# Selection rounds with immediate units, and one of three counts on ScalarE

### What is the reference?

```python
T = b * s                                   # 8192
C = int(T * F_C / E)                        # 1024
flat_x = hidden_states.reshape(T, d)
logits = flat_x @ gate_w.T
scores = jax.nn.softmax(logits, axis=-1).T
topk_weight, topk_idx = jax.lax.top_k(scores, C)
xg = flat_x[topk_idx]
g = jnp.einsum('ecd,eid->eci', xg, Wg)
u = jnp.einsum('ecd,eid->eci', xg, Wu)
h = jax.nn.gelu(g, approximate=False) * u
eo = jnp.einsum('eci,edi->ecd', h, Wd)
eo = eo * topk_weight[..., None]
flat_out = jnp.zeros_like(flat_x).at[topk_idx.reshape(-1)].add(eo.reshape(-1, d))
out = flat_out.reshape(b, s, d)
sg = hidden_states @ Sg.T
su = hidden_states @ Su.T
shared = jax.nn.gelu(sg, approximate=False) * su @ Sd.T
return out + shared
```

### What was edited?

The rounds are written out in place of loops, so that each round's unit is a constant of the instruction and the `unit` tile goes. VectorE counts two candidates instead of three. ScalarE counts the third with a sign and a row sum over the 1,024 scores; candidates are moved down by one half, so that the sign is never of zero, and a second small ScalarE instruction turns the sum of signs into a count. TensorE's `count` now waits for both engines. The base of the next candidates (`place`) is written to PSUM instead of SBUF, from a table of constants. ScalarE's loop over the shared blocks is also written out, with `third_count` at fixed places in it.

```diff
+NTOP, NREST = 7, 8
+UNITS = [float(4 ** n) for n in (*reversed(range(NTOP)), *reversed(range(NREST)))]
...
+    c[:, C_QUART:C_END] = np.outer(UNITS, np.arange(4) / 4).reshape(1, -1)
...
-        cand, cand_next, times = (sb(n, [P, 4]) for n in ("cand", "cand_next", "times"))
-        unit = sb("unit", [P, 2, 4])
+        signs = sb("signs", [P, 1])
+        cand, times = (sb(n, [P, 4]) for n in ("cand", "times"))
...
+        place = psYT[:, 0:4]
...
+            def third_count(n):
+
+                wait(act, s_tot, n - 1)
+                if n == NTOP + 1:
+                    act.sem_inc(s_below, 1)
+                    return
+                act.wait_ge(s_cand, n)
+                act.wait_ge(s_top, 1 if n <= NTOP else 2)
+                act.activation(sel[:, :], (top if n <= NTOP else rest)[:, :], ACT.Sign, bias=cand[:, 3:4], scale=-1.0,
+                               accum_out=signs[:, :]).then_inc(s_signs, 1)
+                act.wait_ge(s_signs, n - int(n > NTOP))
+                act.activation(cnt[:, 2:3], signs[:, :], ACT.Copy, bias=CAP / 2.0, scale=-0.5).then_inc(s_below, 1)
+
-            def shared(i, par):
+            def shared(i, par, counts=(None, None, None)):
                 b, q = i - 1, 1 - par
+
+                def between(n):
+                    if counts[n] is not None:
+                        third_count(counts[n])
+
                 if live(i):
                     for c in range(SC):
                         wait(act, s_sgps, i * SC + c + 1)
                         wait(act, s_hs, (i - 1) * SC + c + 1)
                         act.activation(sgg[:, c], psSG[c][:, :], ACT.Gelu).then_inc(s_sgg, 1)
+                        between(c)
                         wait(act, s_sups, i * SC + c + 1)
                         act.activation(suc[:, c], psSU[c][:, :], ACT.Copy).then_inc(s_suc, 1)
...
+                between(2)
                 if live(b):
                     wait(act, s_sops, b + 1)
...
-            sweep(act, shared, 1)
+            shared(0, 0, (None, None, 1))
+            shared(1, 1, (None, 2, None))
+            for j in range(1, 5):
+                shared(j * 2, 0, (j * 3, None, j * 3 + 1))
+                shared(j * 2 + 1, 1, (None, j * 3 + 2, None))
+            shared(10, 0, (NCOUNT - 1, None, NCOUNT))
+            for i in range(11, NB + 1):
+                shared(i, i % 2)
...
-            def round_of(bits, n, par):
-
-                q, again = 1 - par, int(bits is rest)
+            def round_of(bits, n):
+
+                again, unit = int(bits is rest), UNITS[n - 1]
                 dve.wait_ge(s_cand, n + again)
-                for m in range(3):
-                    last = dve.tensor_scalar((junk, gtm, eqm)[m][:, :], bits[:, :], cand[:, m + 1:m + 2], None, ALU.is_ge, ALU.add,
+                for m in range(2):
+                    last = dve.tensor_scalar((junk, gtm)[m][:, :], bits[:, :], cand[:, m + 1:m + 2], None, ALU.is_ge, ALU.add,
                                              accum_out=cnt[:, m:m + 1])
                 last.then_inc(s_cnt, 1)
-                dve.tensor_scalar(unit[:, q, :], unit[:, par, :], 0.25, None, ALU.mult).then_inc(s_bit, 1)
-                dve.wait_ge(s_bit, n + 1 + again)
-                dve.scalar_tensor_tensor(cand_next[:, :], times[:, :], unit[:, q, 0:1], cand[:, 0:1].broadcast_to([P, 4]),
-                                         ALU.mult, ALU.add).then_inc(s_next, 1)
+                quarters = cst[:, C_QUART + 4 * (n - 1):C_QUART + 4 * n]
+                dve.tensor_scalar(place, quarters, cand[:, 0:1], 1.0 / unit, ALU.add, ALU.mult).then_inc(s_next, 1)
                 dve.wait_ge(s_tot, n + again)
                 dve.tensor_scalar(ge[:, :], psTOT[:, 0:3], quota[:, :], None, ALU.is_ge, ALU.add, accum_out=step[:, :]).then_inc(s_step, 1)
                 dve.wait_ge(s_next, n)
                 dve.wait_ge(s_step, n)
-                dve.scalar_tensor_tensor(cand[:, :], unit[:, par, :], step[:, :], cand_next[:, :], ALU.mult, ALU.add).then_inc(s_cand, 1)
-
-            round_of(top, 1, 0)
-            round_of(top, 2, 1)
-            with dve.Fori(1, NTOP // 2) as j:
-                round_of(top, j * 2 + 1, 0)
-                round_of(top, j * 2 + 2, 1)
-            round_of(top, NTOP, 0)
+                dve.tensor_scalar(cand[:, :], place, step[:, :], unit, ALU.add, ALU.mult).then_inc(s_cand, 1)
+
+            for n in range(1, NTOP + 1):
+                round_of(top, n)
...
             def count(n):
 
                 wait(pe, s_cnt, n)
+                wait(pe, s_below, n)
                 pe.matmul(psTOT[:, 0:3], same_expert, cnt[:, :], start=True, stop=True).then_inc(s_tot, 1)
```

More of the change, by code:

```diff
@@ L51 @@
 FG = 4
-C_IDENT, C_HEAD, C_SAME, C_PREF, C_UPPER, C_DIFF, C_SEL2, C_SLOT, C_BLK, C_END = np.cumsum(
-    [0, P, P, P, P, P, P, HEADS, ST, E]).tolist()
+NTOP, NREST = 7, 8
+UNITS = [float(4 ** n) for n in (*reversed(range(NTOP)), *reversed(range(NREST)))]
+C_IDENT, C_HEAD, C_SAME, C_PREF, C_UPPER, C_DIFF, C_SEL2, C_SLOT, C_BLK, C_QUART, C_END = np.cumsum(
+    [0, P, P, P, P, P, P, HEADS, ST, E, 4 * len(UNITS)]).tolist()
 def constants():
@@ L300, in program @@
         s_accst = [sem(f"s_accst{n}") for n in range(2)]
-        s_sT, s_SE, s_cnt, s_tot, s_step, s_thr, s_cand, s_bit, s_top, s_quota, s_next = (
-            sem(n) for n in ("s_sT", "s_SE", "s_cnt", "s_tot", "s_step", "s_thr", "s_cand", "s_bit", "s_top", "s_quota", "s_next"))
+        s_sT, s_SE, s_cnt, s_tot, s_step, s_thr, s_cand, s_top, s_quota, s_next = (
+            sem(n) for n in ("s_sT", "s_SE", "s_cnt", "s_tot", "s_step", "s_thr", "s_cand", "s_top", "s_quota", "s_next"))
+        s_signs, s_below = sem("s_signs"), sem("s_below")
         s_pick, s_pickps = sem("s_pick"), sem("s_pickps")
@@ L319, in program @@
         NPOOL0, NDVE0 = 10, 4
-        NTOP, NREST = 7, 8
         SOFT = 5
@@ L788, in _ @@
             halves = SE[:, :].bitcast(U16).rearrange("p (n h) -> p n h", h=2)
-            top_unit, rest_unit = float(4 ** (NTOP - 1)), float(4 ** (NREST - 1))
-            dve.memset(unit[:, 0, :], top_unit).then_inc(s_bit, 1)
             dve.memset(quota[:, :], float(CAP)).then_inc(s_quota, 1)
             dve.wait_ge(s_pool0, NPOOL0)
-            dve.tensor_scalar(cand[:, :], times[:, :], top_unit, None, ALU.mult).then_inc(s_cand, 1)
+            dve.tensor_scalar(cand[:, :], times[:, :], UNITS[0], -0.5, ALU.mult, ALU.add).then_inc(s_cand, 1)
             dve.wait_ge(s_SE, 1)
             dve.tensor_copy(top[:, :], halves[:, :, 1]).then_inc(s_top, 1)
-            dve.wait_ge(s_bit, 1)
             dve.wait_ge(s_quota, 1)
             dve.wait_ge(s_top, 1)
-            def round_of(bits, n, par):
-                q, again = 1 - par, int(bits is rest)
+            def round_of(bits, n):
+                again, unit = int(bits is rest), UNITS[n - 1]
                 dve.wait_ge(s_cand, n + again)
-                for m in range(3):
-                    last = dve.tensor_scalar((junk, gtm, eqm)[m][:, :], bits[:, :], cand[:, m + 1:m + 2], None, ALU.is_ge, ALU.add,
+                for m in range(2):
+                    last = dve.tensor_scalar((junk, gtm)[m][:, :], bits[:, :], cand[:, m + 1:m + 2], None, ALU.is_ge, ALU.add,
                                              accum_out=cnt[:, m:m + 1])
                 last.then_inc(s_cnt, 1)
-                dve.tensor_scalar(unit[:, q, :], unit[:, par, :], 0.25, None, ALU.mult).then_inc(s_bit, 1)
-                dve.wait_ge(s_bit, n + 1 + again)
-                dve.scalar_tensor_tensor(cand_next[:, :], times[:, :], unit[:, q, 0:1], cand[:, 0:1].broadcast_to([P, 4]),
-                                         ALU.mult, ALU.add).then_inc(s_next, 1)
+                quarters = cst[:, C_QUART + 4 * (n - 1):C_QUART + 4 * n]
+                dve.tensor_scalar(place, quarters, cand[:, 0:1], 1.0 / unit, ALU.add, ALU.mult).then_inc(s_next, 1)
                 dve.wait_ge(s_tot, n + again)
@@ L815, in round_of @@
                 dve.wait_ge(s_step, n)
-                dve.scalar_tensor_tensor(cand[:, :], unit[:, par, :], step[:, :], cand_next[:, :], ALU.mult, ALU.add).then_inc(s_cand, 1)
-            round_of(top, 1, 0)
-            round_of(top, 2, 1)
-            with dve.Fori(1, NTOP // 2) as j:
-                round_of(top, j * 2 + 1, 0)
-                round_of(top, j * 2 + 2, 1)
-            round_of(top, NTOP, 0)
+                dve.tensor_scalar(cand[:, :], place, step[:, :], unit, ALU.add, ALU.mult).then_inc(s_cand, 1)
+            for n in range(1, NTOP + 1):
+                round_of(top, n)
             dve.wait_ge(s_cand, NTOP + 1)
-            dve.tensor_copy(thrf[:, :], cand[:, 0:1]).then_inc(s_thr, 1)
+            dve.tensor_scalar(thrf[:, :], cand[:, 0:1], 0.5, None, ALU.add).then_inc(s_thr, 1)
             dve.wait_ge(s_thr, 1)
@@ L829, in _ @@
             dve.tensor_scalar(thr_top[:, :], thrf[:, :], float(2 ** 16), None, ALU.mult).then_inc(s_thr, 1)
```

(7 more changed lines are left out.)

### What did one profiled run look like?

One profiled execution on the slowest core, in us unless ns is written; L12 is line 12 of the kernel. 1 busy time (PEld: TensorE's weight loads), 2 busy tenths in 40 slices (PEclk: granted clock), 3 DMA queues, 4 the chain that ended last, 5 costly groups with the idle time before them and its releaser, 6 DMA issues. The chain is left out here.

```text
span 696.5 us, 10863 instructions
## 1 busy us (share of the span) xinstructions
PE 564.7 (81%) x3464; PEld 459.7 (66%) x3464; DVE 473.7 (68%) x1164; ACT 266.1 (38%) x477; POOL 403.4 (58%) x394
## 2 busy tenths in 40 slices
PE   5999999995778777799999999999999999991000
PEld 4788888863445454578888877889877888881000
DVE  2888889985999998555555565554565555655295
ACT  3455555545234333433333234323333233330065
POOL 1223333323345456775777777777777777867374
PEclk9999999996899999989999999999999999996555
DMA  6133332313996554732443233443239635883774
GB/s 205 47 92 90 90 88 78 79 58 111 155 248 193 168 167 152 210 90 82 133 129 127 77 120 124 129 129 125 74 116 335 191 99 146 194 204 28 149 200 151
DMA packets 137947, 93.75 MB, mean 135 GB/s; under 512 B 23858, under 2 KB 126386, under 8 KB 137908
## 3 DMA queue, kind: packets, MB, share of 16 engines
q1 hardware_dynamic: 125456, 70.10, 36.1%
q0 software_dynamic: 12160, 23.09, 12.5%
q10 hardware_dynamic: 292, 0.07, 0.1%
HBM read 54.43 MB, written 38.80 MB: 134 GB/s over the span
## 5 line engine op out<-in xcount | busy, mean ns | idle before, releaser
L509 POOL DMA_INDIRECT picking<-rows,idx x128 | 122.4, 957 | 38.9 <-issue 38.6
L522 POOL DMA_INDIRECT rows<-work,idx x104 | 103.8, 998 | 43.3 <-issue 28.7
L907 DVE TENSOR_TENSOR hT<-work,bank 128x512 f32<-128x512 f32 x128 | 87.7, 685 | 59.6 <-PE bank L1203 48.2
L1233 PE MATMUL bank<-work,hT 128*128 128x128 f32 x1024 | 119.3, 275 | 0.0
L1233 PEld LDWEIGHTS bank<-work,hT 128*128 128x128 f32 x1024 | 118.0, 192 | 1.2
L1201 PE MATMUL bank<-xgTh,wguh 128*128 128x512 f32 x256 | 103.8, 405 | 17.1 <-DVE hT L907 17.0
L631 ACT ACTIVATE work<-bank 128x512 f32<-128x512 f32 x128 | 76.6, 599 | 100.2 <-PE bank L1203 99.9
L1203 PE MATMUL bank<-xgTh,wgul 128*128 128x512 f32 x256 | 100.5, 393 | 0.0
L1202 PE MATMUL bank<-xgTl,wguh 128*128 128x512 f32 x256 | 100.3, 392 | 0.0
L932 DVE TENSOR_TENSOR xgTl<-bank,xgTh 128x512 fp32r<-128x512 f32 x32 | 22.1, 691 | 79.7 <-ACT xgTh L641 79.7
L1201 PEld LDWEIGHTS bank<-xgTh,wguh 128*128 128x128 f32 x256 | 48.4, 189 | 35.9 <-issue 20.2
(11 more groups left out here) (172 smaller groups left out, 1008.9 us busy)
## 6 DMA issues: line engine op xcount, KB each, us to landing
rows<-zeros SPq DMA_DIRECT2D x24, 512.0 KB, 4.9
rows<-work SPq DMA_DIRECT2D x32, 256.0 KB, 2.4
work<-in_wgu SPq DMA_DIRECT2D x16, 512.0 KB, 3.6
work<-rows SPq DMA_DIRECT2D x16, 512.0 KB, 4.0
work<-in_xT SPq DMA_DIRECT2D x16, 256.0 KB, 2.8
work<-in_x SPq DMA_DIRECT2D x16, 256.0 KB, 3.1
work<-in_wd SPq DMA_DIRECT2D x16, 256.0 KB, 3.8
rows<-X SPq DMA_DIRECT2D x8, 512.0 KB, 5.0
```

The costliest lines, as they stand in the source:

```text
L509: pool.indirect_dma_start(out=xg[:, e % NXG, a, 0:last - first], out_offset=None, in_=rows[acc_of(e) // 2 if carries(e) else 0], in_offset ...
L522: pool.indirect_dma_start(out=table, out_offset=where, in_=eo[:, e % 2, a, :], in_offset=None, element_offset=at).then_inc(s_scat[acc_of(e ...
L907: dve.tensor_tensor(hT[:, k % IC, part], gg[:, k % 2], psUU[k % 2][:, :], ALU.mult).then_inc(s_h, 1)
L1233: last = pe.matmul(psX[h][:, a * D:(a + 1) * D], hT[:, m, chunk], wd_s[:, q, m, :], start=(m == 0), stop=(m == IC - 1))
```

### How long did it take before?

| what | value |
|---|---|
| median of 3 runs | 701.27 us (698.26 to 701.43) |
| the profiled execution | 698.38 us, span 696.5 us |
| TensorE (PE) busy | 564.7 us, 81% |
| VectorE (DVE) busy | 473.7 us, 68% |
| ScalarE (ACT) busy | 266.1 us, 38% |
| GpSimd (POOL) busy | 403.4 us, 58% |
| the three counts of all rounds (L805), 45 instructions | 55.2 us on VectorE, 1,276 ns each |

### What was expected?

VectorE paces the selection rounds before the change, TensorE after it: rounds fall from 5.44 us to 4.3 to 4.6 us, about 1.0 us each, some 13 us over 15 rounds, giving 688.5 us, between 684 and 695 us.

### Did it help?

Faster: a run takes 2.9% less time than it did.

The changed kernel takes 680.81 us (median of 4 runs, 678.09 to 681.83) against 701.08 us for the kernel before (698.26 to 701.43): a ratio of 0.9713, 95% interval 0.9675 to 0.9752. The two profiled executions lie closer together than the medians: their spans are 696.5 and 680.0 us, 16.5 us apart, because the profiled execution of the kernel before took 698.38 us, near the fastest of its runs, and the changed one's was the slowest of its four.

What follows compares the result with a forecast made beforehand.

Steps and rivals of the forecast that it cites:

- TensorE takes over as the limit: In the 15 selection rounds: TensorE, not VectorE, sets the pace after the change, with rounds of 4.3 to 4.6 us.
- How much TensorE needs in a round: Selection rounds: TensorE's busy share, 64.72 of 82.00 us, times the 5.44 us round gives 4.3 us.
- VectorE's own chain would be 3.8 us: Selection rounds: 5.44 us less the 1.20 us third count is 4.24 us; the partly hidden unit multiply's removal leaves 3.8 us.
- ScalarE has room for the third count: Selection rounds: sign about 1.02 us plus 0.3 us step fits, tightly, beside ScalarE's existing 2.0 us a round.
- sign and Gelu need different tables: ScalarE in each round: two 1.28 us table loads make rounds some 6.2 us, kernel near 712 us; slower given 0.06.
- the first two rounds gain less: First two selection rounds: less than the about 1.0 us gain of the others, as TensorE runs at a low clock.
- the gain reaches the end almost whole: After the rounds: serial chain to the first gather, then TensorE-bound routed experts, so some 13 us is kept almost whole.

### Why was the prediction wrong in its size, and what the main cause is?

A selection round is three counts of scores, their sum on TensorE, and a few VectorE steps on three or four elements that move the candidates. The main cause: a round fell from 5.40 to 3.74 us in the late rounds because two things left VectorE's serial chain together, the third count (1.20 us, now on ScalarE beside the other two) and the waits of the small steps for GpSimd's products (up to about 1 us each). Neither does it alone. With the third count put back on VectorE and the rest of the change kept, rounds took 4.76 us and the kernel 690.36 us. With only the third count moved, they took 5.04 us and the kernel 689.69 us. With the whole change except that the candidates' base lay in SBUF, they took 4.73 us and the kernel 687.95 us. With all of it the kernel took 680.81 us, and TensorE set the pace of 3.74 us.

**That TensorE takes over as the limit** was right. With VectorE's two counts cut to half of the scores, the late rounds stayed at 3.73 us and the kernel at 681.32 us, while TensorE was busy 28.00 of 28.00 us.

**How much TensorE needs in a round** is the step that failed. The prediction took its busy share before the change, 64.72 of 82.00 us, times the round of 5.44 us: 4.3 us. It added up to 0.3 us, which left a gain of about 1.0 us a round. The measured need is 3.74 us, and the gain 1.66 us in the late rounds. The busy share held more than the need, for three reasons that the trace of the kernel before shows.

First, the stretch of 82 us reached 28 us past the rounds, where TensorE was busy 22.82 of 28.00 us. From 216 to 257 us, with the rounds alone, the share is 31.37 / 41.00 = 0.77, where the need was 3.74 / 5.40 = 0.69.

Second, for a few microseconds TensorE ran at a lower clock. After a wait of 1.60 us for counts, its granted clock from 229.5 to 234.2 us was 0.64, a mean between its two levels of 1.2 and 2.4 GHz, and its groups of matmuls started 1.60, 1.71 and 1.06 us apart:

```profile
229.79 1.81 PE L1110 MATMUL bank<-X1T,wsgu_s 128*128 x2 [0.20 <-issue]
...
231.39 1.92 PE L1113 MATMUL bank<-X1T,wsgu_s 128*128 x2
...
233.10 1.23 PE L1110 MATMUL bank<-X1T,wsgu_s 128*128 x2
...
234.16 1.02 PE L1113 MATMUL bank<-X1T,wsgu_s 128*128 x2
```

Without gaps and at a granted clock of 1.00 such groups start 0.86 us apart in the changed kernel. This made 1.8 us of the 3.5 us by which the busy time of the last seven rounds, 29.6 us, exceeds seven times 3.74 us.

Third, tails before gaps make about the rest. A group is shown as 1.02 us long, though the next one can start 0.86 us after it; when nothing follows, the tail counts as busy. A count behind a wait is shown as 0.39 us, and the next matmul starts 0.25 us behind it in most rounds; without the wait it starts 0.14 us behind. Over the six waits of these rounds I estimate 1.6 to 1.8 us.

The Trainium skill says (Perfetto Trace Analysis, Identifying the Most-Contended Engine) that the busy share of matmuls is no good measure of how near to the limit TensorE is. This trace agrees, by 0.77 against 0.69. The reason that the Trainium skill gives there is that pipelined matmuls look smaller in a trace; here the busy time was larger than the need.

**That VectorE's own chain would be 3.8 us** was near: the rounds with three counts took 4.76 us, and less one count of 1.20 us that is 3.56 us. But the prediction counted on the dropped unit multiply alone, and the reason is also where operands lie, which it did not weigh. With the base in SBUF, and the unit multiply gone all the same, both small steps averaged 0.85 and 0.84 us, and those that started while GpSimd was at work ended with its products; with the base in PSUM they took 0.22 us each time. The 1.07 us that the prediction gave as the time of the unit multiply were such a wait too. The multiply ended at 224.55 us, and this product of GpSimd at 224.52 us:

```profile
223.26 1.26 POOL L485 TENSOR_TENSOR work<-work 128x512 f32<-128x512 f32 x1 [0.25 <-ACT work L611]
```

Ten of the fifteen unit multiplies before the change ended within 0.03 us of a product's end and took 0.59 to 1.22 us; the other five took 0.16 or 0.17 us. The Trainium skill has a rule for this (SBUF — State Buffer, Who interferes with whom): a VectorE instruction with two SBUF inputs, or in a mode that uses two ports, shares a port pair with GpSimd, and the later of the two waits for the whole of the other. This case's traces agree in what they can show, ends 0.02 or 0.03 us apart; which port is held no run here shows.

**That ScalarE has room for the third count** was right. The sign took 1.14 us, its read-out and the small step 0.19 and 0.20 us, and ScalarE was busy 23.76 of 28.00 us. The rival, that sign and Gelu need different tables, did not come: there is one table load of 1.28 us ahead of all rounds. The Trainium skill (ScalarE: Activation LUTs, Table sets: the hidden batching unit) says that cheap functions, copy among them, stand in every set. The trace agrees for Copy, and shows the same for sign.

**That the first two rounds gain less** was right: 1.36 and 0.89 us. The reason given, TensorE's low clock, fits the second round only. There TensorE was busy throughout, before at a granted clock of 0.64 and after at 0.76, both means between its two levels. In the first round, before the change, it was busy for 1.20 of the 4.87 us from 173 us on, so it was not the limit.

**That the gain reaches the end almost whole** was nearly right, but two losses were not foreseen. In one round ScalarE waited for a store to land and the sign waited behind it in the queue; in the next TensorE, which had waited for that sign, ran at a granted clock of 0.72. Together that cost 4.5 us inside the rounds. With half of the score-row stores moved out of the front of the store queue, those rounds took 3.85 and 3.73 us and the kernel 674.82 us. And of the 18.7 us by which the rounds ended earlier, 2.0 us were lost before the first list of tokens, which leaves about the 16.5 us between the spans of the two traces. The medians of the runs lie 20.3 us apart, because the profiled execution before was near the fastest of its kernel and the one after was the slowest of its own. Why runs of one kernel spread by 3 to 4 us stays open.

### What carries over to other kernels?

Before work is moved to another engine, ask what will limit the stage afterwards, and read that engine's need from a stretch where it runs without gaps and at its full granted clock (here 0.86 us from the start of one group of matmuls to the next), not from its busy share in a stretch where it waits. Tiny VectorE steps in a serial chain beside a busy GpSimd can cost a whole GpSimd instruction each (1.2 us instead of 0.2 us); a PSUM operand in place of an SBUF one took that wait away here at no cost. When a stage speeds up, look at in-order queues that also wait for stores: the stores now come in less time, and whatever stands behind the wait is late too (here one wait of 3.90 us).

### What did the runs show that was not expected?

- Two remedies that each bring about 10 us gave 20 us together, but not because they are independent. In the late rounds they gave 0.64 and 0.36 us alone and 1.66 us together: with only the third count gone, the small steps met GpSimd's products more often (the base's step went from a mean of 0.22 us to one of 0.91 us in these rounds).
- With the base in SBUF the collision became regular: in each of the last eight rounds the update of the candidates took 0.98 or 0.99 us. A likely reason, not tested, is that each round's end sets off the next products.
- A store that lands late set the end of a round to within 0.33 us (199.23 us with VectorE's counts halved and 199.56 us in the changed kernel), although the first kernel came to it 2.7 us earlier than the other (190.27 and 192.99 us).
